# Attention and sparse feed-forward layer: the up product as seven block products on pairs of tiles, with the scores inside its jobs

## What was changed

Two tiles form a pair, and two chunks of w1 (128 rows, one from each half) form a job. A job computes the 2 x 2 blocks of its result with seven block products instead of eight (Strassen–Winograd): weight sums on GpSimd, token sums once for each pair, copies on ScalarE and additions on VectorE. Results go through DRAM (`h_d`) and come back by chunk in the down stage. All 32 scores of the pair stand in its seven jobs, five to a job. The transposes and token sums of the first pair stand in the drain of attention, those of the second in the down stage of the first pair. w2 is loaded and split anew for each tile. All is one block; the class `Products` holds what queries and feed-forward share.

```diff
+class FeedForward(Products):
+    JOBS = [NI // 2, NI // 2]
+    FIRST_JOB = [0, NI // 2]
+    H_RING, USED_RING, W2_RING = 3, 2, 2
+    SCORES = TC * FQ
+    IN_JOB = 5
...
+    def choose(self, dve, T, m):
+        c, f = m // FQ, m % FQ
+        number = self.SCORES * T + m
+        scores = self.score_bank(m)[:, 0:FN].rearrange("p (b s) -> p b s", s=SPARSE)
+        dve.wait_ge(self.score_done, number + 1)
+        self.nc.vector.tensor_reduce(self.top[:, m % 2], scores, AXIS.X, ALU.max).then_inc(self.top_done, 1)
+        dve.wait_ge(self.top_done, number + 1)
...
+        self.nc.vector.tensor_tensor(to, scores, self.top[:, m % 2].unsqueeze(2).to_broadcast([P, FB, SPARSE]),
+                                     ALU.is_equal).then_inc(self.chosen_done, 1)
...
+    def score(self, pe, T, m):
...
+        wait(pe, self.chosen_done, number - 1)
+        self.nc.tensor.matmul(self.score_bank(m)[:, 0:FN], self.t_s[T % 2][:, c * P:(c + 1) * P],
+                              self.c2_s[:, f * FN:(f + 1) * FN], start=True, stop=True).then_inc(self.score_done, 1)
...
+    def down(self, pe, number):
+        T, i = number // NI, number % NI
+        pe.wait_ge(self.used_low, number + 1)
+        pe.wait_ge(self.w2_low, number + 1)
+        for c in range(TC):
+            if i == 0 and T % 2 == 0:
+
+                pe.wait_ge((self.c21_copied, self.c12_added)[c % 2], NI // 2 * (T // 2 + 1) - 1 + c // 2)
+            elif i == 0:
+                pe.wait_ge(self.y_done, TC * (T - 1) + c + 1)
...
         @block.vector
...
+            for p in range(2):
+                first, last = ff.FIRST_JOB[p], ff.FIRST_JOB[p] + ff.JOBS[p] - 1
+                for job in range(first, last + 1):
+                    chosen = scores_of_job(job)
+                    if job > first:
+                        ff.add_c12(dve, job - 1)
+                    ff.low_w1(dve, job + 1)
+                    for score in chosen[:2]:
+                        ff.choose(dve, *score)
+                    ff.add_c11(dve, job)
+                    ff.low_w2(dve, job + 1)
+                    for score in chosen[2:]:
+                        ff.choose(dve, *score)
+                    if job == last:
+                        ff.use(dve, 2 * NI * p)
+                    ff.add_c22(dve, job)
+                ff.low_used(dve, 2 * NI * p)
+                ff.add_c12(dve, last)
+                for slot in range(2 * NI):
...
         @block.tensor
...
             for k in range(TB, SLOTS + TB):
                 u, j = k // TB, k % TB
-                if u == at.DRAIN + 1 and j in range(at.XT_AT, at.XT_AT + KC):
-                    front.transpose(pe, 0, j - at.XT_AT, at.front_banks)
-                if u == at.DRAIN + 1 and j == at.T_AT:
-                    pe.wait_ge(shared.c1_low, 1)
-                    front.project_t(pe, 0, at.front_banks)
...
+                if k >= SLOTS and DRAIN_PIECES[j]:
+                    ff.transpose_piece(pe, 0, DRAIN_PIECES[j][0])
                 at.project_out(pe, k, 1)
+                if k >= SLOTS and len(DRAIN_PIECES[j]) > 1:
+                    ff.transpose_piece(pe, 0, DRAIN_PIECES[j][1])
+                if k >= SLOTS and DRAIN_T[j] is not None:
+                    ff.project_t(pe, DRAIN_T[j])
...
+            for p in range(2):
+                first, last = ff.FIRST_JOB[p], ff.FIRST_JOB[p] + ff.JOBS[p] - 1
+                for job in range(first, last + 1):
+                    scores = scores_of_job(job)
+                    ff.p1(pe, job)
+                    if job > first:
+                        ff.p4(pe, job - 1)
+                    ff.score(pe, *scores[0])
+                    if job > first:
+                        ff.p3(pe, job - 1)
+                    ff.score(pe, *scores[1])
+                    ff.p2(pe, job)
+                    if job < last:
+                        ff.score(pe, *scores[2])
+                    ff.p6(pe, job)
+                    if job < last:
+                        ff.score(pe, *scores[3])
+                    ff.p5(pe, job)
+                    if job < last:
+                        ff.score(pe, *scores[4])
+                    else:
+                        ff.transpose_chosen(pe, 2 * NI * p)
+                    ff.p7(pe, job)
+                ff.mask(pe, 2 * NI * p)
+                ff.transpose_chosen(pe, 2 * NI * p + 1)
+                ff.p4(pe, last)
+                ff.mask(pe, 2 * NI * p + 1)
+                ff.p3(pe, last)
+                for slot in range(2 * NI):
+                    number = 2 * NI * p + slot
+                    if slot + 2 < 2 * NI:
+                        ff.transpose_chosen(pe, number + 2)
+                    ff.down(pe, number)
+                    if p == 0:
+                        if slot in PIECE_SLOT:
+                            ff.transpose_piece(pe, 1, PIECE_SLOT.index(slot))
+                        if slot in T_SLOT:
+                            ff.project_t(pe, 2 + T_SLOT.index(slot))
+                    if slot + 2 < 2 * NI:
+                        ff.mask(pe, number + 2)
...
-            def body(T, first, last):
-                pe.wait_ge(front.t_low, 2 * (T + 1))
-                wait(pe, used_done, NI * T)
-                for i in range(NI):
-                    number = NI * T + i
-                    if first:
-                        pe.wait_ge(w1_low, i + 1)
-                    wait(pe, relu_done, number - 1)
-                    for half in range(2):
-                        if i < TC * FQ // 2:
-                            score(T, 2 * i + half)
-                        for c in range(KC // 2 * half, KC // 2 * (half + 1)):
-                            last_mm = three_passes(nc, h_ps[i % 2][:], w1_parts(i, c),
-                                                   [xT[:, s, c] for s in range(2)], c == 0, c == KC - 1)
-                    last_mm.then_inc(h_done, 1)
...
```

More of the change, by code:

```diff
@@ L118, in __init__ @@
         self.x1_stored = n.sem("x1_stored")
[L119 to L228, removed]
@@ L231 @@
[L231 to L245, removed]
+class Products:
     S4, A22, A11, A12, S1, S2, S3 = range(7)
@@ new lines, in token_sum @@
+    def token_sum(self, engine, e, which):
+        xf = self.xf
+        if which == 0:
+            self.blocks_ready(engine, e, 6)
+        if which == 1:
+            self.blocks_ready(engine, e, 8)
+        wait(engine, self.t_sum, 4 * e + which)
+        to, a, b = [(self.B11, self.B12, self.B11), (self.B12, self.B22, self.B12),
+                    (self.B22, self.B22, self.B11), (self.B21, self.B21, self.B22)][which]
+        engine.tensor_tensor(xf[:, to], xf[:, a], xf[:, b], ALU.subtract).then_inc(self.t_sum, 1)
@@ new lines, in copy_xT, with root, high_w1 @@
+    def copy_xT(self, act, e, i):
+        act.wait_ge(self.xT_done, self.pieces_until(e) + i + 1)
+        self.xf_free(act, e, i)
+        self.nc.scalar.activation(self.xf[:, i // 2, i % 2], self.piece_bank(i)[:], ACT.Copy).then_inc(self.xT_copied, 1)
+    def root(self, act, tile):
+        act.wait_ge(self.var_done, tile + 1)
+        self.nc.scalar.activation(self.std[:, tile % 2], self.var[:, tile % 2], ACT.Sqrt).then_inc(self.std_done, 1)
+    def high_w1(self, act, job):
+        if job >= self.ALL_JOBS:
+            return
+        act.wait_ge(self.s_sum, 4 * job + 3)
+        wait(act, self.p_done[7], job - 1)
+        self.nc.scalar.activation(self.wop[:, job % 2, self.A11:, 0], self.wraw[:, job % 2, self.RAW_A11:],
+                                  ACT.Copy).then_inc(self.w_high1, 1)
@@ new lines, in high_w2, with copy_bank @@
+    def high_w2(self, act, job):
+        if job >= self.ALL_JOBS:
+            return
+        act.wait_ge(self.s_sum, 4 * job + 4)
+        wait(act, self.p_done[3], job - 1)
+        self.nc.scalar.activation(self.wop[:, job % 2, :self.A11, 0], self.wraw[:, job % 2, :self.RAW_A21],
+                                  ACT.Copy).then_inc(self.w_high2, 1)
+    def copy_bank(self, act, job, done, head, tile, copied):
+        act.wait_ge(done, job + 1)
+        wait(act, self.q_stored[job % 2], 32 * (job // 2))
+        self.nc.scalar.activation(self.qo_part(job, head, tile), self.of_bank(job, self.bank_a(job)), ACT.Copy,
+                                  scale=self.scale(job)).then_inc(copied, 1)
@@ new lines, in copy_p1, with copy_u2, copy_u3, copy_c21 @@
+    def copy_p1(self, act, job):
+        self.copy_bank(act, job, self.p_done[1], 0, 0, self.p1_copied)
+    def copy_u2(self, act, job):
+        self.copy_bank(act, job, self.p_done[6], 0, 1, self.u2_copied)
+    def copy_u3(self, act, job):
+        self.copy_bank(act, job, self.p_done[7], 1, 1, self.u3_copied)
+    def copy_c21(self, act, job):
+        self.copy_bank(act, job, self.p_done[4], 1, 0, self.c21_copied)
+    def low_sums(self, dve, e, which):
+        dve.wait_ge(self.t_high, 4 * e + which + 1)
+        of = self.xf[:, [self.B11, self.B12, self.B22, self.B21][which]]
+        to = self.sums(e, which)
```

(244 more changed lines are left out.)

1109 lines of the change are left out of this document (515 added, 594 removed).

## The program it belongs to

```
x   = x + xattn(layernorm(x), ctx)                # 32 query heads of 128, 4 key groups
xf  = layernorm(x)                                # 2048 tokens x 512
inter = xf @ c1.T @ c2.T                          # rank 16, 1792 scores a token
blk = inter.reshape(2048, 56, 32)
idx = argmax(blk, -1) + arange(0, 1792, 32)       # one of each 32 is used
h   = relu(w1[idx] . xf)
x   = x + h @ w2t[idx]
```

## Where the time went without the edit

| what | us |
|---|---|
| time, median of 3 runs (1502.57 to 1508.48) | 1504.87 |
| time of the profiled execution | 1504.13 |
| its span | 1502.4 |
| PE busy | 1469.1 (98%) |
| DVE busy | 838.2 (56%) |
| ACT busy | 765.6 (51%) |
| POOL busy | 448.0 (30%) |

### Its profile

The page is one execution under the profiler, slowest core; times in us unless marked ns, Lnnn a source line. Parts: engine busy times, 40 slices in busy tenths (PEclk is TensorE's granted clock), DMA queues, the critical chain, the costliest instruction groups (busy, mean ns, idle before and its releaser), DMA issues. The chain is left out here.

```text
span 1502.4 us, 21949 instructions
## 1 busy us (share of the span) xinstructions
PE 1469.1 (98%) x7384; PEld 1215.0 (81%) x7384; DVE 838.2 (56%) x1567; ACT 765.6 (51%) x2010; POOL 448.0 (30%) x399
## 2 busy tenths in 40 slices
PE   7999999999999899999999999999989999999999
PEld 6778888888888688888888888888877787787876
DVE  6725543434457466666666666666646464564634
ACT  5454455344456366666666666666733422313222
POOL 5762345423341133333333333333425300000000
PEclk9999999999999999999999999999999999999999
DMA  7435444345643645444444554445314201020010
GB/s 254 152 119 204 168 154 154 148 147 196 216 163 113 206 134 166 141 141 163 160 134 140 168 168 132 134 166 169 136 44 168 77 29 56 1 84 1 28 43 29
DMA packets 88541, 195.55 MB, mean 130 GB/s; under 512 B 7664, under 2 KB 24048, under 8 KB 87152
## 3 DMA queue, kind: packets, MB, share of 16 engines
q1 hardware_dynamic: 87280, 188.90, 36.9%
q10 hardware_dynamic: 1152, 5.24, 0.9%
HBM read 135.40 MB, written 58.72 MB: 129 GB/s over the span
## 5 line engine op out<-in xcount | busy, mean ns | idle before, releaser
L828 POOL TENSOR_TENSOR at_wo_s<-at_wo_raw,at_wo_s 128x512 fp32r<-128x512 f32 x128 | 163.6, 1278 | 440.9 <-ACT at_wo_s L873 440.9
L856 ACT ACTIVATE at_e<-bank,at_negmax 128x128 f32<-128x128 f32 x512 | 180.9, 366 | 177.5 <-DVE at_negmax L907 177.4
L77 PE MATMUL bank<-at_wo_s,at_o 128*128 128x512 f32 x512 | 222.0, 434 | 5.6 <-DVE at_o L899 2.9
L79 PE MATMUL bank<-at_wo_s,at_o 128*128 128x512 f32 x512 | 202.4, 395 | 0.0
L78 PE MATMUL bank<-at_wo_s,at_o 128*128 128x512 f32 x512 | 200.9, 392 | 0.0
L584 DVE SCALAR_TENSOR_TENSOR pr_qo<-bank,pr_qo 128x512 f32<-128x512 f32 x120 | 82.6, 688 | 183.9 <-PE bank L79 103.7
L503 ACT ACTIVATE pr_qo<-bank 128x512 f32<-128x512 f32 x160 | 95.6, 598 | 174.4 <-PE bank L79 172.7
L77 PE MATMUL bank<-pr_odd,pr_wop 128*128 128x512 f32 x400 | 159.4, 399 | 2.4 <-ACT pr_qo L503 1.5
L79 PE MATMUL bank<-pr_odd,pr_wop 128*128 128x512 f32 x400 | 156.2, 391 | 0.0
L78 PE MATMUL bank<-pr_odd,pr_wop 128*128 128x512 f32 x400 | 156.1, 390 | 0.0
L953 PEld LDWEIGHTS bank<-at_k,at_q 128*128 128x128 f32 x1024 | 134.1, 192 | 17.5 <-issue 4.3
(11 more groups left out here) (164 smaller groups left out, 3322.0 us busy)
## 6 DMA issues: line engine op xcount, KB each, us to landing
q_d<-pr_qo SPq DMA_DIRECT2D x64, 512.0 KB, 2.7
at_q<-q_d SPq DMA_DIRECT2D x64, 512.0 KB, 3.6
at_wo_raw<-wo SPq DMA_DIRECT2D x128, 256.0 KB, 2.6
pr_wraw<-w_pairs SPq DMA_DIRECT2D x40, 512.0 KB, 3.3
v_d<-pr_vo SPq DMA_DIRECT2D x32, 256.0 KB, 2.0
k_d<-pr_qo SPq DMA_DIRECT2D x16, 512.0 KB, 3.0
at_k<-k_d SPq DMA_DIRECT2D x16, 512.0 KB, 4.1
at_v_raw<-v_d SPq DMA_DIRECT2D x32, 256.0 KB, 5.2
```

The costliest lines, as they stand in the source:

```text
L77: nc.tensor.matmul(out, sh, mh, start=start, stop=False, skip_group_check=read_between)
L79: return nc.tensor.matmul(out, sl, mh, start=False, stop=stop, skip_group_check=read_between)
L828: self.nc.gpsimd.tensor_tensor(to[:, 1], self.wo_raw[:, number % 2], to[:, 0], ALU.subtract).then_inc(self.wo_low, 1)
L856: last = self.nc.scalar.activation(self.e[:, i], self.s_ps[:, i * KEYS:(i + 1) * KEYS], ACT.Exp, bias=self.negmax[:, i:i + 1], accum_out=s ...
```

## Forecast, written ahead of the run

The prediction took TensorE to set the time before, and a loop of TensorE and VectorE to set most up jobs after. -19 + 33 + 6 - 8 = +12 us on 1504.9 gave 1516 us, range 1494 to 1532.

## Timing with the edit

The kernel now needs 1.8% more time.

| | before | changed |
|---|---|---|
| time, median (us) | 1503.72 (1502.53 to 1508.48) | 1532.55 (1529.24 to 1534.60) |
| span of the profiled execution (us) | 1502.4 | 1527.5 |

The ratio is 1.0177, with a 95% interval of 1.0149 to 1.0204: the kernel became slower by about 29 us. The forecast was 1516 us, at most 1532.

The account below looks back on a forecast made before the run.

Parts of the forecast that it names:

- Saved products: Up product on TensorE: 672 products of 512 columns fall to 588, which would take away 84 x 0.2275 = 19 us.
- The loop: Up jobs: TensorE and VectorE wait for each other, 13.4 us a job, 2.8 above TensorE's work; 33 us lost.
- Smaller terms in the feed-forward part: Three changes of tile or pair wait for accumulators to be read, layer norm crowds two down stages; together about +6 us.
- The join of attention and feed-forward: Attention to feed-forward: one block, earlier statistics and the removed gap recover idle time and slow products, about -8 us.

## Review

### Why the prediction was right in its direction and wrong in its size

**The cause of the slower kernel is the order of the up product's jobs, not their work.** Each job's five scores, three additions and two weight splits tie VectorE to TensorE in a loop: product 3 can't start before TensorE has gone through the job's fifth score, products 7, 1 and 4 and the next score; VectorE's addition waits for product 3; a split, a second addition, a second split and three choices (maximum and marking of a score) stand behind it, and the next fifth score waits for the third of them. A round takes 13.06 us against 10.6 us of work on TensorE. Only reordering these commands, with the same work, took the kernel from 1532.55 us to 1513.35 us (one choice moved ahead of the addition) and to 1507.1 us (score, product 3 and the weights' copy moved too); the up stages then last 161 us instead of 192 us, and 172.5 us before the change.

- **Saved products: 84 x 0.2275 = 19 us.** Right in kind: with the loop open, the up stages are 12 us shorter than before (160.8 against 172.5), their ends included.
- **The loop: 13.4 us a job, 33 us lost.** The mechanism and the round were right (13.06 us at the full clock), from durations of the kernel before. Together with the 19 us saved it should have made the up stages 14 us longer; they became 19.6 us longer.
- **The clock was missing from the sum.** In half of the ten steady jobs the 1.87 us wait ahead of the third score was followed by products at 0.43 us instead of 0.23 us, and the round took 14.4 us. With that wait filled by useless products all steady rounds took 13.2 us and the up stages 7 us less. That is about the 6 us by which the up stages were mis-sized; it rests on one profile, as that kernel's time (1530.85 us) can't be told from the changed kernel's.
- **Smaller terms in the feed-forward part: +6 us.** The down stages became 5.1 us longer, although one tile's transposes and rank-16 product had left them. The size came out partly by luck. Of its two reasons one shows: waits of up to 0.7 us for the low part of the used values and of up to 1.2 us for the masked values, 6.2 us in all (all waits of the down stages before: 2.5 us), nearly all where layer norm of two tiles is in VectorE's queue. The other, waits for accumulators to be read where tiles change, does not appear among TensorE's waits.
- **The join of attention and feed-forward: -8 us. This is the step that failed.** It gave +0.4 us. One block in place of two removed a gap of 2.85 us, but its place was taken by a wait of 3.75 us for VectorE, which adds the last attention tile behind the token sums and splits of two tiles; another wait of 3.68 us, behind the layer norm, stands in place of two of 1.84 and 2.91 us. So TensorE's idle time in the drain stayed at 7.5 us (7.6 before). The slow products did go (granted clock 1.00 against 0.96), but the drain now holds a second tile's transposes and its rank-16 product, and it took 47.6 us instead of 44.6. That it became only 0.4 us in the sum is luck: TensorE's idle time where attention begins (500 to 530 us) fell from 6.5 to 3.0 us, which was not forecast and whose cause stays open, and the last attention scores came 2.6 us earlier. I had counted what was taken out and not what was put in. This is read from the two traces; no run changed the drain alone.

-19 + 33 + 6 - 8 = 12 us was forecast (1516.9 us, put down as 1516); the profile gives 19.6 + 5.1 + 0.4 = 25 us, the medians 29 us. So the join is mis-sized by 8 us, the up stages by 6 and the down stages by 1 the other way. The remaining 4 us between profile and medians are not explained: the profiled execution was the fastest of the four timed.

Nor was the loop the whole truth about order. By it alone, product 3 ahead of product 4 should have saved 14 to 20 us; the kernel took 1563.21 us instead. A second branch, product 4, the copy of its bank and the copy of the next weights on ScalarE, was ready in the changed kernel only 0.5 us before the split began (1163.4 and 1163.9 us), and the swap lengthened it. With those two copies exchanged as well the kernel took 1517.69 us. What remains open is how much of the down stages' 5 us is due to w2 being loaded and split for each tile; no run took that alone.

The Trainium skill, "Perfetto Trace Analysis", section Identifying the Most-Contended Engine, says that the engine with the highest occupancy is the most contended one and is to be optimized first, where TensorE is judged by its weight loads' busy share (or by its share of peak) instead of by its matmuls'. In the first up stage here TensorE's weight loads were busy for 65.5 and VectorE for 68.8 of 95.9 us, and neither share set the pace: leaving the maxima out took about 20 us of work from VectorE in that stage and brought the kernel to 1515.33 us, no more of a gain than one choice moved (1513.35 us). The same page of the Trainium skill, section Optimization Strategy, says to follow the gaps of the engine that is being optimized to the semaphore behind them. Following TensorE's gaps did lead to the loop, and following them one step only is how the second branch was missed.

### What to carry to other kernels

When two engines wait for each other inside a repeated job, write down every cycle of waits through their in-order queues and add up the durations on it; the pace is the longest cycle, even if each engine's work fits. Before moving a command, follow all branches that leave it, those through a third engine too: one may lie half a microsecond behind. And when work is moved to a join, count what the join now has to do, not only the gap that it loses.

### What the runs showed of the hardware

The granted clock of TensorE did not answer to equal waits equally. After 1.87 us of idle time in one job the products started 0.23 us apart, in the next after the same wait 0.43 us apart, and with 12 useless products in that wait the up stages of the profile took 185.0 us instead of 192.1. The Trainium skill, "TensorE: Matmul & The Clock Gate", section "Wait — 56ns, not 53.3ns?", gives 426.7 and 215.7 ns from start to start for back-to-back products of 512 columns at the two levels of 1.2 and 2.4 GHz. The trace agrees with the first (0.43 us) and shows 0.2275 us for the second, 12 ns more, in products that each load weights of their own; what the 12 ns are due to, no run shows.
